# A decoder layer on eight cores: context products a step earlier, second convolutions and weight turnings spread over more steps

### What does this kernel compute?

```python
x = x + attention(layernorm(x))                       # 16 heads of 32, causal
# cross part: 32 heads of 8 channels, length 512 after a reshape of ctx
kv  = einsum('bhil,bhjl->bijhl', ctx, ctx)            # products of channel pairs
y   = causal_convolution(kv, ssm_kernel) + kv * D     # one filter for each head
x = x + einsum('bijhl,bhil->bjhl', y, layernorm(x))
xq, w1q = quant(layernorm(x)), quant(w_gate_up)       # scale = max|.|/127 by row
h = silu(gate) * up                                   # gate, up = xq @ w1q.T
x = x + quant(h) @ quant(w_down).T
```

### What was edited?

`pairs` of chunk c moves from two steps to three steps before its convolution, both halves from one step to two steps, and the loads of the third and fourth context group follow (steps 6 and 11 for 8 and 12). The convolutions of heads 12 to 31, two in a step, had the steps 12, 13, 14, 16, 17, 19, 20, 21, 23, 24 and have 12, 13, 15, 17, 18, 20, 22, 23, 25, 27. The 22 turnings of the first weight had steps 12 to 26 and have 12 to 30; those from step 25 on are all copied by ScalarE. From the third unit of the first weight on, the maxima of its rows are found four steps before its first turning instead of three.

```diff
+ACT_SETS_FROM = 25
 def set_step(u, k):
-    return 3 + (3 * u + k) * 10 // (3 * DT) if u < DT else 12 + (2 * (u - DT) + k) * 15 // N_W1
+    return 3 + (3 * u + k) * 10 // (3 * DT) if u < DT else 12 + (2 * (u - DT) + k) * 19 // N_W1
 def conv_step(h):
-    return h if h < 12 else 12 + (h - 12) // CHUNK * 14 // 10
+    return h if h < 12 else 12 + (h - 12) // CHUNK * 17 // 10
+
+def pairs_step(c):
+    return conv_step(c * CHUNK) - 3
 def on_act(job):
-    return job[0] in ("C", "T", "N") or job[0] == "W" and (job[1] + job[2]) % 2 == 0
+    return job[0] in ("C", "T", "N") or job[0] == "W" and ((job[1] + job[2]) % 2 == 0 or set_step(*job[1:]) >= ACT_SETS_FROM)
...
-                if s in (8, 12):
-                    load_ctx(s // 4)
+                if s in (6, 11):
+                    load_ctx(2 + s // 8)
...
             pairs_low(0)
+            pairs(1)
...
-                    if conv_step(c * CHUNK) - 1 == s:
+                    if pairs_step(c) + 1 == s:
                         pairs_low(c)
-                    if conv_step(c * CHUNK) - 2 == s:
+                    if pairs_step(c) == s:
                         pairs(c)
...
-                    if conv_step(c * CHUNK) - 1 == s:
+                    if pairs_step(c) + 1 == s:
                         pairs_high(c)
...
-                    if first_set(u) - 3 == s:
+                    if first_set(u) - (3 if u < DT + 2 else 4) == s:
                         find_maxima(u)
                         find_scales(u)
```

### What does the profiler show before the change?

The page is one execution under the profiler, slowest core; times in us unless marked ns, Lnnn a source line. Parts: engine busy times, 40 slices in busy tenths (PEclk is TensorE's granted clock), DMA queues, the critical chain, the costliest instruction groups (busy, mean ns, idle before and its releaser), DMA issues. The chain is left out here.

```text
span 238.0 us, 5000 instructions; the slowest of 8 cores (234.4 to 238.0 us)
## 1 busy us (share of the span) xinstructions
PE 192.8 (81%) x1854; PEld 145.2 (61%) x1854; DVE 172.9 (73%) x463; ACT 130.9 (55%) x275; POOL 101.5 (43%) x135
## 2 busy tenths in 40 slices
PE   7639888969989988896899959595794965959983
PEld 2228776749778867685788849484342745425541
DVE  0455746577989968679668688986459998477973
ACT  2082655648768878776839953333517222436860
POOL 1205663773786577657626402012016221046622
PEclk9968999999999999797999977887599795879999
DMA  5999639994455788987520000002600000000112
GB/s 112 292 261 201 221 73 221 306 364 94 122 148 119 264 195 215 275 222 208 184 83 3 3 1 0 3 0 32 261 0 0 1 0 3 0 0 0 44 47 88
DMA packets 16752, 27.76 MB, mean 117 GB/s; under 512 B 895, under 2 KB 9241, under 8 KB 16601
## 3 DMA queue, kind: packets, MB, share of 16 engines
q1 hardware_dynamic: 16297, 26.79, 39.4%
q10 hardware_dynamic: 432, 0.66, 1.2%
HBM read 26.30 MB, written 1.14 MB: 115 GB/s over the span
## 5 line engine op out<-in xcount | busy, mean ns | idle before, releaser
L537 PE MATMUL g_ps<-kv_s,toep 128*128 128x288 f16 (+3 forms) x128 | 30.2, 252 | 6.8 <-POOL kv_s L423 4.3
L713 ACT ACTIVATE prob<-masked,negmax 128x128 f32<-128x128 f32 x64 | 25.7, 451 | 17.8 <-DVE negmax L869 17.7
L423 POOL TENSOR_TENSOR kv_s<-kv_f,kv_s 128x576 f16<-128x576 f32 x16 | 20.5, 1280 | 26.0 <-ACT kv_s L728 26.0
L538 PE MATMUL g_ps<-kv_s,toep 128*128 128x288 f16 (+3 forms) x128 | 29.9, 252 | 0.0
L539 PE MATMUL g_ps<-kv_s,toep 128*128 128x288 f16 (+3 forms) x128 | 28.0, 252 | 0.0
L721 ACT CAST pT_hi<-t_ps 128x384 f16<-128x384 f32 x32 | 15.4, 480 | 16.1 <-PE t_ps L590 15.8
L482 PE MATMUL g_ps<-xT,wqkv 128*128 128x256 f16 x64 | 18.2, 285 | 6.0 <-DVE xT L785 5.2
L1067 POOL TENSOR_TENSOR up<-up,gate 128x512 f32<-128x512 f32 (+1 forms) x12 | 14.1, 1180 | 20.8 <-ACT gate L1268 20.8
L875 DVE TENSOR_TENSOR pT_lo<-t_ps,pT_hi 128x384 f16<-128x384 f32 x32 | 17.7, 554 | 5.7 <-ACT pT_hi L721 5.4
L869 DVE CUSTOM_DVE_ANT_0 masked<-s_ps,mask_f 128x128 f32<-128x128 f32 x64 | 20.1, 351 | 2.0 <-PE s_ps L580 2.0
L898 DVE TENSOR_REDUCE w_max<-w_rows 128x2 f32<-128x1024 f32 (+1 forms) x15 | 19.8, 1317 | 2.4 <-DMA w_rows<-in_w 2.4
(11 more groups left out here) (221 smaller groups left out, 561.3 us busy)
## 6 DMA issues: line engine op xcount, KB each, us to landing
toep<-taps_split SPq DMA_DIRECT2D x16, 512.0 KB, 6.4
w_rows<-in_w SPq DMA_DIRECT2D x11, 512.0 KB, 5.0
w_rows<-in_w SPq DMA_DIRECT2D x4, 704.0 KB, 15.8
c_in<-in_ctxr SPq DMA_DIRECT2D x4, 384.0 KB, 10.8
s_b<-w_scales SPq DMA_DIRECT2D x1, 1408.0 KB, 6.5
x_sb<-in_x SPq DMA_DIRECT2D x2, 512.0 KB, 12.0
y<-in_wqT SPq DMA_DIRECT2D x1, 1024.0 KB, 10.7
y<-in_wkT SPq DMA_DIRECT2D x1, 1024.0 KB, 14.1
```

Source lines behind the costliest of these rows:

```text
L423: nc.gpsimd.tensor_tensor(low, kv_f[:].rearrange("p n c -> p (n c)"), high, ALU.subtract).then_inc(kv_low, 1)
L537: nc.tensor.matmul(dst, th[:, 0, cols], kv[:, 0, 0:(LT - d) * YW], start=d == 0, stop=False)
L538: nc.tensor.matmul(dst, th[:, 0, cols], kv[:, 1, 0:(LT - d) * YW], start=False, stop=False)
L713: ins = nc.scalar.activation(prob[s % 2][:, at:at + w], masked[s % 2][:, at:at + w], ACT.Exp, bias=negmax[:, s % 2, t:t + 1], scale=-1.0)
```

### How fast was the old version?

| what | before |
|---|---|
| time, median of 2 runs | 239.59 us (238.2 to 240.98) |
| profiled execution: its time | 239.91 us |
| its span on the slowest core | 238.0 us |
| TensorE busy | 192.8 us (81%) |
| VectorE busy | 172.9 us (73%) |
| ScalarE busy | 130.9 us (55%) |
| GpSimd busy | 101.5 us (43%) |
| mean granted clock of TensorE | 0.90 |

### Faster or slower?

Run time went up by 1.3%.

The changed kernel takes 242.33 us (median of 11 runs, 241.39 to 243.51), the kernel before 239.0 us (10 runs). The ratio is 1.0133, with a 95% interval of 1.0104 to 1.0163: slower by 1.3%. The profiled execution took 241.19 us. Two lines of its page show that the engines do the same work as before (TensorE 193.5 us against 192.8, VectorE 173.5 against 172.9), and two costly groups show what moved: columns are busy time, mean of one, idle time before it and what ended it.

What follows compares the result with a forecast made beforehand. Up to some 130 us hand-overs set the pace, then VectorE. Terms of 4.3, 3.4 and 2.4 us made 10.1 us at most, less than half counted, about 4 us, giving 235.5 us, between 231.5 and 239.5.

Steps and rivals of the forecast that it cites:

- The 4.3 us of waits for the low halves vanish with an earlier step, at no cost: In the attention loop, TensorE's 4.3 us of waits for GpSimd's low halves should vanish with products and halves a step earlier.
- For VectorE only the weight copies taken from it count, some tenths: In steps 25 on, the weight copies taken from VectorE were held to be worth only some tenths.
- Two heads and four turnings behind step 26 are free, since VectorE sets the pace there: Two convolution heads and four weight turnings move behind step 26, where VectorE sets the pace: 3.4 us of TensorE time.
- About 10 us at most, of which less than half counts: Three terms in steps 12 to 30 sum to at most 10.1 us; less than half counted, about 4 us.
- The clock recovers with the waits: Over 20 us at granted clocks 0.92 and 0.84, 2.4 us is lost; part follows the waits and goes with them.
- The rival: step 27 with two heads at a low clock slows VectorE, 243 us: Step 27's two heads and turnings at low clock run before probabilities and mixes, VectorE waits: some 243 us, chance 0.05.

### Why was the prediction wrong?

The prediction was 235.5 us, between 231.5 and 239.5, with a small chance of a slower kernel; 242.33 us were measured, 1.3% slower than before. The measured outcome has two causes, each shown by altering it alone in the changed kernel:

| changed kernel, ratio to before (95% interval) | row maxima in step 23 | row maxima in step 22 |
|---|---|---|
| all halves a step earlier | 1.0133 (1.0104 to 1.0163) | 1.0014 (0.9986 to 1.0043) |
| chunks 0 to 7 at the old steps | 1.0046 (1.0016 to 1.0076) | 0.9954 (0.9926 to 0.9983) |

The main cause is the place of one search for row maxima. Respreading the weight turnings, with the row maxima four steps ahead of them instead of three, moved it from step 21 to step 23, where it stands ahead of the query statistics on VectorE. Step 23 grew from 3.4 to 7.4 us, and TensorE, after a wait of 2.98 us for the query rows, ran the convolutions behind them at half clock. Moving this search to step 22, and nothing else, takes the ratio from 1.0133 to 1.0014 (238.3 us). TensorE's job order and its half clock do not explain the loss by themselves: with the convolutions put ahead of the turning that waits they ran at full clock, and the kernel still took 241.7 us (4 runs). The second cause is the earlier halves in the first twelve steps, 45.0 us instead of 42.5; undoing those alone takes the ratio to 1.0046.

- *The 4.3 us of waits for the low halves vanish with an earlier step, at no cost.* The waits did vanish, but the price was left out, and this is the first step that failed. The change was taken to act on steps 12 to 30, yet the products and halves for the convolutions before step 12 moved too, and steps 0 to 12 were put at nothing. Earlier halves change when GpSimd and ScalarE stop for each other: ScalarE waits 1.33 us for products in step 2 and 0.85 us for a convolution of its own step in step 11. With the earlier products alone, without the spreading, the kernel was slower by 1.45% (ratio 1.0145, 4 runs), and TensorE's waits for a PSUM bank that VectorE holds rose from 0.7 to 2.7 us.
- *For VectorE only the weight copies taken from it count, some tenths.* This step failed most. The prediction followed the copies and put the row maxima at nothing, though their step is derived from the same function. In VectorE's order one search came ahead of the query statistics, which TensorE, ScalarE and GpSimd all need for step 25.
- *Two heads and four turnings behind step 26 are free, since VectorE sets the pace there.* Right: steps 26 to 31 take 21.5 us before and after. But the two heads before them went from step 23 to step 25, behind a job that waits, and there a head cost 1.81 us instead of 0.93. The turnings were priced too high as well: 0.39 us is the length of a record, and from one start to the next it is 0.23 us (104.18 to 104.41 in the kernel before).
- *About 10 us at most, of which less than half counts.* About 4 us were counted. Steps 12 to 23 fell by more, from 45.1 to 38.1 us, but two searches, two heads and four turnings of that were only put off to step 23 and later. With both costs undone 2.5 us are left to step 31, and the kernel took 236.8 us, 0.5% faster than before: even without the two failures the sum was too large.
- *The clock recovers with the waits.* Hardly: it rose from 0.84 to 1.00 from 100 to 110 us, but fell from 0.92 to 0.83 in the 10 us before, so that the mean of the two stretches went from 0.88 to 0.92. The new wait cost it elsewhere: 0.54 from 130 to 137 us.
- *The rival: step 27 with two heads at a low clock slows VectorE, 243 us.* Near in time by luck, not by its mechanism: VectorE's steps behind step 26 did not grow, and with the heads still in step 27, moving the search alone brought the kernel back to 238.3 us.

The Trainium skill, Perfetto Trace Analysis, "Tensor Engine Instruction (MATMUL, LD_WEIGHTS)", says that TensorE's queue can pull weight loads ahead of matmuls, while ScalarE, VectorE and GpSimd are strictly first in, first out. The trace of the changed kernel agrees so far as it shows no matmul pulled ahead: the low halves of the two heads were ready at 127.43 us, yet their first matmul started at 132.57, behind the waiting query turning.

### What carries over to other kernels?

When a schedule is given by functions of a step, list everything that is derived from them, for every engine, before pricing a change; one search that moved by accident cost 1.2% of the time, where the moves on purpose, without the two costs, won 0.5%. Earlier production was not free: it moved the waits between GpSimd and ScalarE, and what stands behind them, and cost 2.5 us in the first twelve steps. Price a wait by a run without it: putting the convolutions ahead of the job that waits ended the wait and the half clock, and won nothing. And compare step by step: a total that changes by 1.3% hid +2.5, -7.0 and +7.2 us.

### What did the runs show of the hardware?

The second half runs the same instructions on every core, yet the tail from step 31 comes in levels: near 78.3, 80.1 and 81.8 us on most cores of the eight kernels' traces. In the kernel that took 236.8 us (both costs undone) it took 76.7 us on core 0 and 81.8 us on core 1. Busy time by stretch of these two cores (PE, PEld, DVE, ACT, POOL, then granted clock, DMA share, GB/s):

```profile
core 0: us, PE busy (x) PEld busy (x) DVE busy (x) ACT busy (x) POOL busy (x), PEclk, DMA share, GB/s
150.00:170.00 20.00, 15.02 (x106) 9.24 (x106) 13.25 (x41) 7.80 (x15) 3.52 (x13) 0.81 0.24 87
...
190.00:210.00 20.00, 16.03 (x91) 9.39 (x92) 14.91 (x41) 10.15 (x18) 7.75 (x8) 0.91 0.00 1
...
core 1: us, PE busy (x) PEld busy (x) DVE busy (x) ACT busy (x) POOL busy (x), PEclk, DMA share, GB/s
150.00:170.00 20.00, 13.66 (x94) 9.27 (x91) 11.75 (x37) 7.58 (x16) 2.51 (x9) 0.66 0.23 87
...
190.00:210.00 20.00, 12.68 (x64) 7.72 (x62) 14.18 (x35) 7.69 (x13) 5.95 (x8) 0.77 0.00 1
```

The core with the longer tail was granted 0.66 and 0.77 where the other had 0.81 and 0.91. Over all eight cores the mean granted clock from 150 to 230 us falls from 0.93 to 0.83 as the tail grows; whether the clock or some wait comes first is not shown. Since the time is that of the slowest of eight cores, one long tail can hide a gain in the first half. In this trace the slowest core is the one with the longest tail, and over the runs 2.5 us to step 31 became 0.5% of the time, 1.1 us by the ratio and 1.6 between the medians. What decides which core gets which clock stays open.
